# A quantised layer run in the background of attention: four steps of two tiles in place of bursts of four or eight

**Profile.** The page is one execution under the profiler, slowest core; times in us unless marked ns, Lnnn a source line. Parts: engine busy times, 40 slices in busy tenths (PEclk is TensorE's granted clock), DMA queues, the critical chain, the costliest instruction groups (busy, mean ns, idle before and its releaser), DMA issues.

```text
span 3480.7 us, 52744 instructions
## 1 busy us (share of the span) xinstructions
PE 3326.6 (96%) x19406; PEld 2853.0 (82%) x19406; DVE 2671.6 (77%) x4949; ACT 2048.8 (59%) x3904; POOL 1057.3 (30%) x1274
## 2 busy tenths in 40 slices
PE   4899999989999999999999999999999999999995
PEld 3778788768888888888888888888888888888884
DVE  5898896767876787876788677886788767876776
ACT  3677777645556565556555656555555565556552
POOL 4786667622222112122121222212212131212112
PEclk8999999999999999999999999999999999999997
DMA  2221122110000000000000001000000010001000
GB/s 85 73 81 58 54 66 73 50 37 13 13 22 29 15 13 13 15 25 25 13 13 13 28 26 33 13 16 25 25 13 16 14 32 25 16 19 31 27 17 20
DMA packets 98525, 104.21 MB, mean 30 GB/s; under 512 B 10336, under 2 KB 88800, under 8 KB 98144
## 3 DMA queue, kind: packets, MB, share of 16 engines
q1 hardware_dynamic: 98272, 100.85, 9.3%
HBM read 87.18 MB, written 13.63 MB: 29 GB/s over the span
## 4 chain that ended last, share of the span: by engine, by line
PE 71%; DVE 6%; ACT 3%; issue 0%; DMA 0%; POOL 0%; DVEq 0%; SPq 0%; ACTq 0%; POOLq 0%
PE at_ps_job L1965 12%; PE at_ps_job L35 7%; PE at_ps_job L37 7%; PE at_ps_job L36 7%; PE at_ps_o L35 6%; PE at_ps_o L37 6%; PE at_ps_o L36 6%; PE at_ps_s L35 6%; PE at_ps_s L36 6%; PE at_ps_s L37 6%; DVE at_neg_max L1892 1%; ACT x_resident L1716 1%; DVE at_probT_lo L1759 1%; PE at_ps_job L646 1%; DVE at_oT_lo L1790 0%; DVE ch_r L97 0%
## 5 line engine op out<-in xcount | busy, mean ns | idle before, releaser
L1675 ACT ACTIVATE at_probT_hi<-at_ps_job 128x512 fp32r<-128x512 f32 x1024 | 611.8, 598 | 888.9 <-PE at_ps_job L1965 886.5
L1759 DVE TENSOR_TENSOR at_probT_lo<-at_ps_job,at_probT_hi 128x512 fp32r<-128x512 f32 x1024 | 703.0, 687 | 274.8 <-ACT at_probT_hi L1675 264.6
L1716 ACT ACTIVATE x_resident<-at_ps_s,at_neg_max 128x1024 f32<-128x1024 f32 x512 | 570.9, 1115 | 151.4 <-DVE at_neg_max L1892 146.3
L1892 DVE TENSOR_REDUCE at_neg_max<-at_ps_s 128x1 f32<-128x1024 f32 x512 | 622.4, 1216 | 5.2
L1965 PE MATMUL at_ps_job<-ident,x_resident 128*128 128x128 f32 x4096 | 613.7, 272 | 5.0 <-DVE at_probT_lo L1759 3.2
L1965 PEld LDWEIGHTS at_ps_job<-ident,x_resident 128*128 128x128 f32 x4096 | 496.0, 140 | 97.7 <-issue 7.4
L35 PE MATMUL at_ps_o<-at_probT_hi,at_v_lo 128*128 128x512 f32 x1024 | 446.3, 436 | 8.9 <-DVE at_oT_lo L1790 7.8
L1651 POOL TENSOR_TENSOR at_w_hi<-at_w_raw,ch_cols 128x256 fp32r<-128x256 f32 x192 | 117.6, 613 | 1107.0 <-PE at_ps_job L37 1086.2
L35 PE MATMUL at_ps_s<-at_k_hi,at_q_lo 128*128 128x512 f32 x1024 | 445.1, 435 | 0.0
L37 PE MATMUL at_ps_o<-at_probT_lo,at_v_hi 128*128 128x512 f32 x1024 | 404.6, 395 | 0.0
L36 PE MATMUL at_ps_s<-at_k_hi,at_q_hi 128*128 128x512 f32 x1024 | 402.0, 393 | 0.0
(11 more groups left out here) (350 smaller groups left out, 7467.3 us busy)
## 6 DMA issues: line engine op xcount, KB each, us to landing
at_w_raw<-attn_w SPq DMA_DIRECT2D x256, 128.0 KB, 2.3
at_w_raw<-mlp_w SPq DMA_DIRECT2D x112, 128.0 KB, 2.3
li_wo_hi<-li_wo_kept SPq DMA_DIRECT2D x24, 256.0 KB, 2.6
li_wo_lo<-li_wo_kept SPq DMA_DIRECT2D x24, 256.0 KB, 3.0
li_wq_hi<-li_wq_kept SPq DMA_DIRECT2D x48, 128.0 KB, 2.1
li_wq_lo<-li_wq_kept SPq DMA_DIRECT2D x48, 128.0 KB, 2.3
x_resident<-x SPq DMA_DIRECT2D x4, 1024.0 KB, 12.6
out<-x_resident SPq DMA_DIRECT2D x4, 1024.0 KB, 5.0
```

The costliest lines, as they stand in the source:

```text
L1675: nc.scalar.activation(ph[:, i // TC, 4 * half:4 * half + 4, (i % TC) * P:(i % TC + 1) * P], c.turned_bank(2 * TB * u + 2 * i + half), ACT ...
L1716: nc.scalar.activation(prob[:, slot % 2, :], ps_s[slot % 2][:], ACT.Exp, bias=nmax[:, slot:slot + 1], accum_out=rsum[:, u % 2, slot:slot + ...
L1759: nc.vector.tensor_tensor(pl[at], c.turned_bank(2 * TB * u + 2 * i + half), ph[at].bitcast(F32), ALU.subtract).then_inc(s_pl, 1)
L1892: nc.vector.tensor_reduce(nmax[:, slot:slot + 1], ps_s[slot % 2][:], AX.X, ALU.max, negate=True).then_inc(s_max, 1)
```

**Old kernel.**

| | before |
|---|---|
| device time, median of 3 | 3480.19 us |
| profiled execution: time, span | 3482.58 us, 3480.7 us |
| busy over the span: PE, DVE, ACT, POOL | 96%, 77%, 59%, 30% |
| 250 to 350 us (linear attention): PE, DVE, POOL busy of 100 us | 97.33, 89.03, 67.16 |
| 350 to 450 us (linear attention): PE, DVE, POOL busy of 100 us | 90.88, 88.40, 68.22 |
| 950 to 1050 us (softmax attention): PE, DVE, POOL busy of 100 us | 100.00, 75.85, 24.27 |
| mean granted TensorE clock, 950 to 1050 us | 1.00 of full speed |

**Reference program.**

```python
x = x + 0.5 * _L0_ffn_ref(_layernorm(x), L0_ffn_weight, L0_ffn_bias)      # QA
x = x + _L0_attn_ref(_layernorm(x), ...)                                  # linear attention
x = x + 0.5 * _L0_ffn_ref(_layernorm(x), L0_ffn_weight, L0_ffn_bias)      # QB
x = x + 0.5 * _L1_ffn_ref(_layernorm(x), ...)                             # routed
x = x + _L1_attn_ref(_layernorm(x), ...)                                  # softmax attention
x = x + 0.5 * _L1_ffn_ref(_layernorm(x), ...)                             # routed

def _L0_ffn_ref(x, weight, bias):
    ...
    x_max = jnp.max(jnp.abs(x), axis=2, keepdims=True)
    x_scale = jnp.maximum(x_max / QMAX, 1e-12)
    x_q = jnp.clip(jnp.round(x / x_scale), QMIN, QMAX).astype(jnp.int8)
    acc = jnp.einsum('bnd,od->bno', x_q.astype(jnp.int32), w_q.astype(jnp.int32))
    y = acc.astype(jnp.float32) * x_scale.astype(jnp.float32) * w_scale[None, None, :]
    return (y + bias).astype(x.dtype)
```

**Modification.** The bias add on POOL, one operation over 8 tiles at step 6, becomes four operations over 2 tiles at steps 5 to 8, each waiting only for the normalised tiles it follows. DVE normalises 2 tiles in each of steps 4 to 7 (before: 4 in each of steps 4 and 5) and measures 2 tiles in each of steps 5 to 8, ahead of the normalising (before: 4 in each of steps 6 and 7). The scale and its reciprocal are taken for 4 tiles at steps 6 and 8 (before: for 8 at step 7). ACT scales and rounds 2 tiles in each of steps 7 to 10 (before: 4 in each of steps 8 and 10). What is computed stays the same.

```diff
     if kind in QUANT:
-        if s == 6:
-            pool.wait_ge(c.q_xn, TB * (n + 1))
-            at = c.group(b, 0, TB)
-            nc.gpsimd.tensor_tensor(at, at, sh.bias_half[:].unsqueeze(1).to_broadcast([P, TB, D]), ALU.add).then_inc(c.q_bias, 1)
+        if 5 <= s < 9:
+            j = s - 5
+            pool.wait_ge(c.q_xn, TB * n + 2 * j + 2)
+            at = c.group(b, 2 * j, 2 * j + 2)
+            nc.gpsimd.tensor_tensor(at, at, sh.bias_half[:].unsqueeze(1).to_broadcast([P, 2, D]), ALU.add).then_inc(c.q_bias, 1)
         if 14 <= s < 18:
             j = s - 14
-            pool.wait_ge(c.q_bias, n + 1)
+            pool.wait_ge(c.q_bias, 4 * n + j + 1)
...
     if kind in QUANT:
-        if s in (8, 10):
-            if s == 8:
-                act.wait_ge(c.q_rec, n + 1)
-            for j in range(s // 2 * 4 - 16, s // 2 * 4 - 12):
+        if 7 <= s < 11:
+            if s in (7, 9):
+                act.wait_ge(c.q_rec, 2 * n + s // 2 - 2)
+            for j in (2 * s - 14, 2 * s - 13):
                 nc.scalar.activation(c.tiles[:, j, :], c.tiles[:, j, :], ACT.Copy, scale=c.rec[:, j:j + 1],
                                      bias=MAGIC).then_inc(c.q_qm, 1)
...
     if kind in QUANT:
-        if s in (4, 5):
-            for j in range(4 * s - 16, 4 * s - 12):
+        if 5 <= s < 9:
+            lo = 2 * (s - 5)
+            dve.wait_ge(c.q_xn, TB * n + lo + 2)
+            nc.vector.tensor_reduce(c.amax[:, lo:lo + 2], c.tiles[:, lo:lo + 2, :], AX.X, ALU.max,
+                                    apply_absolute_value=True).then_inc(c.q_amax, 1)
+        if 4 <= s < 8:
+            for j in (2 * s - 8, 2 * s - 7):
                 layernorm_tile(nc, sh, c.tiles[:, j, :], c.x(b, j), j).then_inc(c.q_xn, 1)
-        if s in (6, 7):
-            lo = 4 * (s - 6)
-            dve.wait_ge(c.q_xn, TB * n + lo + 4)
-            nc.vector.tensor_reduce(c.amax[:, lo:lo + 4], c.tiles[:, lo:lo + 4, :], AX.X, ALU.max,
-                                    apply_absolute_value=True).then_inc(c.q_amax, 1)
-        if s == 7:
-            dve.wait_ge(c.q_amax, 2 * n + 2)
-            nc.vector.tensor_scalar(c.scale[:], c.amax[:], 1.0 / QMAX, 1e-12, ALU.mult, ALU.max).then_inc(c.q_sc, 1)
-            dve.wait_ge(c.q_sc, n + 1)
-            nc.vector.reciprocal(c.rec[:], c.scale[:]).then_inc(c.q_rec, 1)
+        if s in (6, 8):
+            h = s // 2 - 3
+            at = slice(4 * h, 4 * h + 4)
+            dve.wait_ge(c.q_amax, 4 * n + 2 * h + 2)
+            nc.vector.tensor_scalar(c.scale[:, at], c.amax[:, at], 1.0 / QMAX, 1e-12, ALU.mult, ALU.max).then_inc(c.q_sc, 1)
+            dve.wait_ge(c.q_sc, 2 * n + h + 1)
+            nc.vector.reciprocal(c.rec[:, at], c.scale[:, at]).then_inc(c.q_rec, 1)
```

**After the run.** The kernel needs nearly the same time, 0.35% less.

The changed kernel takes 3468.07 us (median of 7 runs, 3466.4 to 3470.05) against 3480.35 us before (7 runs, 3477.25 to 3482.98): 12.3 us less, ratio 0.9965 with a 95% interval of 0.9955 to 0.9975. Both profiled executions lie some 2 us above their medians (3470.05 and 3482.58 us), so their difference, 12.5 us, is nearly that of the medians.

What follows compares the result with a forecast made beforehand. PE was taken as bound in softmax attention, and as waiting for DVE and POOL in linear attention. About 10 of 15 us idle and half of 8 us low clock gave 14 us, so 3466 us, range 3455 to 3477.

Steps and rivals of the forecast that it cites:

- The main cause: Linear attention: the 4.6 us POOL bias add holds DVE's operation on SBUF operands, usually 0.6 us, to 4.77 us; PE waits.
- PE's idle time, about 10 of 15 us back, and half of 8 us lost to a low clock: Four linear-attention layers: roughly 15 us PE idle and some 8 us half clock; about 10 us and half the 8 return.
- A short add can hold DVE by at most about 1 us, in steps where DVE has a little slack: Linear attention: each of four 1.27 us adds holds DVE at most about 1 us, in steps of some 5 us.
- Halving the bursts of normalising, measuring and rounding helps the same way: Background layers' normalising, measuring and rounding: smaller bursts help like the split add; no separate size; extra operations cost DVE 0.5 us per layer.
- its stall: Second layer, linear attention: DVE stands still about 4.3 us; behind it PE is busy 2.5 of 8 us, clock 0.50.
- Softmax attention should give nothing: Three layers in softmax attention: PE busy 100.00 of 100 us, DVE undisturbed through the bias add, so no gain.
- The forecast's strongest way to the other side: Linear attention, DVE near 89% busy: 16 short adds cause small PE waits every step, time near 3489 us; chance of slower 0.05.

**Why the prediction was right, and where it missed.**

The forecast was 3466 us (3455 to 3477), and 3468.07 us was measured. The main cause is the one it named. Of the seven quantised layers in the background four lie in linear attention, and there one POOL add of 4.6 us over eight tiles held the DVE operation on SBUF operands that met it, up to 4.80 us in place of 0.41 undisturbed, and PE waited for DVE. Three measurements show it. Without the add the kernel took 3466.28 us, 14.5 us less than before, all of it in linear attention. With four memsets of 4.04 us in all in place of the add, which take POOL about as long but read nothing, it took 3464.89 us. With the add alone split into four, linear attention was 11.2 us shorter in the profiled execution, against 11.7 us with the whole change.

Point by point:

- *PE's idle time, about 10 of 15 us back, and half of 8 us lost to a low clock.* The sum was 14 us, the measured gain 12.3. Up to query step 55, behind the last of the four layers, PE's idle time fell by 7.2 us and the busy time of the same 1697 matmuls by 4.3 us, with the granted clock up from 0.94 to 0.97. So the clock's part came about as forecast, and the idle time is the term that was mis-sized: without the add it falls by 8.7 us, not by 15, and the busy time by 7.7 (the trace of the kernel before is 2.2 us above its median, so both are rather too large). The forecast thus put what there was to win at 23 us, where taking the add away gained 14.5, and expected to win 14 of it (about 60%), where the change won 12.3. The two errors pull against each other, and that 3468.07 came so near to 3466 is in part luck.
- *A short add can hold DVE by at most about 1 us, in steps where DVE has a little slack.* The first half held: the longest elu operation went from 4802 to 1479 ns, and without any add it is 1528, so what is left need not be the add's. The second half describes the second layer badly: from query step 3 to step 10 DVE is busy for 36.76 of 39.21 us before. Even so the split alone shortened this stage to 36.78 us, 2.4 of the 3.3 us that the add costs there (35.91 us without it).
- *Halving the bursts of normalising, measuring and rounding helps the same way.* This step failed at the second layer and held at others. At the second layer the stage of 39.21 us took 39.06 with the whole change, where the forecast counted its stall among the largest gains: the split alone had won 2.4 us, and the regrouping gave 2.3 of them back. With the regrouping alone, the add left whole, the stage took 40.20 us. Normalising in four steps is held for 4.2 us by POOL's operations in place of 3.1, but the holds of all operations come to 8.0 us in the change and to 7.9 with the split alone, so which of them makes PE wait is not shown. At the third layer the shorter bursts gain 2.0 us (query step 26 to 28 takes 10.45 us in place of 12.45, with the add whole or split), and in softmax attention 0.3 to 0.8 us at each of three layers. From step 10 to step 55 the whole change took 214.77 us, the split alone 217.29, the kernel before 220.61. The kernel with DVE and ACT regrouped and the add left whole took 3479.86 us, ratio 0.9998 (0.9989 to 1.0007); it has the long add two steps later than before, and its gains and losses cancel.
- *Softmax attention should give nothing.* That was read from the long add, and for it it is true: taking the add away changed softmax attention by 0.2 us. But the forecast did not see that the split alone is a loss there. POOL is idle at that point, and starts the first short add as soon as two tiles are normalised; where the burst has four, the third waits, 2.35 us in place of 1.37 in each of the six bursts. With the add alone split, softmax attention became 6.3 us longer and the whole kernel took 3477.59 us. Letting each short add wait for all four tiles brought that down to 0.4 us and the time to 3471.57. In the change the two-tile steps do this, each normalising takes 0.73 us or less, and softmax attention became 1.5 us shorter, which is what the shorter bursts gain.

The result is thus not the sum of its parts: split alone 3.2 us, regrouping alone 1.0 us (not resolved), both 12.3 us. The forecast's strongest way to the other side, many small holds that each make PE wait, is seen only at the second layer, and there it cancels the gain but costs nothing more.

**What to carry to other kernels.**

A long POOL operation that reads SBUF can cost DVE its whole length (here an elu of 4.80 us beside an add of 4.57) when the DVE operation that comes up is of a kind that it holds. Cut it into pieces, and look in the trace at which DVE operations meet each piece, and at what stands behind the held one: with the long add two steps later and shorter bursts, the first layer was 4.5 us shorter though the add still held the elu for 3.8 us. Pieces with looser waits start earlier, so also ask what they will now start beside; make them wait until a burst of DVE operations of the held kind is over. Adding up the holds does not give the gain: 8.0 and 7.9 us of holds went with stages of 39.06 and 36.78 us. Look for it stage by stage, since a whole time near the old one can hide a large gain and a large loss.

**What the runs showed of the hardware.**

- Which DVE operations POOL holds: an elu with both tensor inputs in SBUF (4.80 us beside the 4.57 us add), normalising a tile with scalars per row (1.68 us for two beside memsets, 0.73 alone), and even a scale operation on 4 elements (4.46 us in place of 0.17). Not held, beside the same kind of add: an operation with one PSUM and one SBUF input (0.67 us), the statistics of a tile (1.07 us for three, as without an add) and the maximum over a tile (1.20 us for four). The Trainium skill (SBUF — State Buffer, "Who interferes with whom") counts copies and `tensor_scalar` in their two-port modes among those that contend and `tensor_reduce` never. The normalising and the scale operation, which are `tensor_scalar`, and the maximum, which is a `tensor_reduce`, agree.
- POOL is held back little in turn: the 28 short adds took 1257 to 1349 ns, median 1292, against 1268 for the same add in the first phase. With the add alone split, those that started inside a burst of normalising took 1.38 to 1.41 us, and the longest of all 1.57.
- A POOL that only writes is cheap for the elu: 4.04 us of memsets at the place of the add cost no time that could be measured (3464.89 us against 3466.28 with nothing there).

Rows for the operations that are not held, with the add alone split, at the second layer (timeline, DVE and then POOL):

```profile
126.02 1.07 DVE L1261 BATCH_NORM_STATS2 ln_stats<-x_resident 128x6 f32<-128x256 f32 x3
127.01 1.20 DVE L566 TENSOR_REDUCE ch_amax<-ch_r 128x4 f32<-128x1024 f32 x1
...
126.66 1.29 POOL L380 TENSOR_TENSOR x_resident<-x_resident,quant_bias_half 128x512 f32<-128x512 f32 x1
```
